# Who takes the remainders of h while the token lists are built: GpSimd or VectorE

## The chip, the cores and the metric

The kernel runs on one core of a Trainium2 chip. A core has a matrix engine (TensorE, "PE" in the profile, with its weight loads as "PEld"), VectorE ("DVE"), ScalarE ("ACT"), GpSimd ("POOL") and a queue for transfers (SyncE, "SP"). They run side by side and meet only at semaphores: an instruction can wait until a counter has reached a number, and can raise a counter when it ends. The metric is the device time of one execution in microseconds.

## What is computed

A transformer block on 16 sequences of 256 tokens, width 256, all in float32: attention with a residual sum, then a layernorm and a feed-forward part made of a shared two-layer network and a mixture of 8 experts. Each token goes to its two best experts, and an expert keeps at most 1280 token slots. Only the second half matters here:

```
z = xf @ proj_w.T + proj_b                       # routing logits, 4096 tokens x 8 experts
topk_w, topk_idx = top_k(softmax(log(sigmoid(z) + expert_bias)), 2)
kept_w, kept_pair = top_k(wmat, cap)             # the 1280 best slots of each expert
xe = xf[pair_tok[kept_pair]]                     # gather of the tokens' rows
h = gelu(einsum('ecd,ehd->ech', xe, fc1_w) + fc1_b)
oe = einsum('ech,edh->ecd', h, fc2_w) + fc2_b    # per expert
y = zeros.at[kept_tok].add(oe * kept_w)          # scatter-add
sh = gelu(xf @ sh1_w.T + sh1_b) @ sh2_w.T + sh2_b   # shared network, hidden width 1024
x = x + sh + y
```

## The kernel before

The program has three blocks in order: `attention`, `route_and_shared` (L1095 is where it ends), and `run_experts`. Between blocks all engines meet: none begins the next block before each has drained the last one. The change lies in `route_and_shared`, which does two things at once.

**The shared network** is 64 steps g = 0 to 63: 8 supertiles of 512 tokens (s = g // 8) times 8 chunks of the hidden width (j = g % 8). A step is `up(g)` on TensorE (six 512-column matmuls into a PSUM bank, L1462), two gelus on ScalarE (the high part of h in fp32r into `h_parts`, L1246, and h in float32 into `h_f`, L1249), one subtraction that gives the remainder of h, its low part (`h_parts[..., 1]` = `h_f` - high part), and `down(g)` on TensorE (twelve 256-column matmuls, L1490). Float32 accuracy comes from high and low parts. The counters are `h_filled` (up), `h_act` (gelus), `h_ready` (remainders) and `y_done` (down). `h_f` and the banks have two buffers: `up(g)` waits for `h_act` g-1, the gelus of g wait for `h_ready` g-1. `down(g)` waits for `h_ready` g+1. After a supertile VectorE runs `drain(s)`, which adds the result to `x_res`: for s >= 4 one add of the bias row (L1289) and two adds from PSUM (L1296); SP then writes the tiles out. `down` of supertile s waits for `drain(s-2)`.

Who makes the remainder is set by `SLOT_TURN`: GpSimd for the steps below it, in a loop (L1224), VectorE for the rest (L1453).

**Routing** runs on VectorE, with small products on TensorE at fixed places among the 128 half steps (half 2g is `up(g)`, half 2g+1 is `down(g-2)`). Its last part builds the token list. In 8 groups of 8 columns VectorE writes one-hot matrices with 24 `tensor_scalar` instructions a group (L1437 to L1439, bf16, from and to SBUF; two buffers, so group n waits for list product n-2 through `listed_part`), and TensorE multiplies each group in at the half steps of `HALF_LIST` (L1539, it waits for `hot`). When all 8 are in, VectorE turns the sum into the list `tok_of` (L1442 to L1444) and raises `listed`. GpSimd waits for `listed` after its own loop of remainders, and then issues 28 indirect transfers (`gather_tile`, L1088) which fetch the rows of the first expert tiles. 12 more follow in the next block, whose first transposes (L1847) need only rows of the 28.

Of the kernel before, what the change touches and what calls it, by code (L numbers as in the profile page):

```python
# [7 lines left out]
F32 = mybir.dt.float32  # L8
# [3 lines left out]
ALU = mybir.AluOpType  # L12
# [33 lines left out]
NS = NT // SUPER  # L46
# [1018 lines left out]
HALF_SUMS = (66, 69, 72)  # L1065
LIST_GROUP = 8
LIST_GROUPS = 2 * NT // LIST_GROUP
HALF_LIST = [82 + 5 * n // 2 for n in range(LIST_GROUPS)]
SLOT_TURN = 52


def route_consts():
# [19 lines left out]
def route_and_shared(nc, ctx0, dram, x_res, common, turn):  # L1092


    with ExitStack() as ctx:  # L1095
        def sb(name, shape, dt=F32):
            return ctx.enter_context(nc.sbuf_tensor(name, shape, dt))
# [15 lines left out]
        JC = SH // P  # L1113
# [11 lines left out]
        h_f = turn["w2_raw"].rearrange("p (n k) -> p n k", n=2)  # L1125
        HB = 4
        h_parts = sb("h_parts", [P, HB, 2, SUPER * P], F32R)
# [85 lines left out]
        def _(pool):  # L1213
# [6 lines left out]

            with pool.Fori(0, SLOT_TURN // HB) as r:
                for b in range(HB):
# [41 lines left out]
        def _(dve):  # L1264
            links = [0]

            def link(ins):

                links[0] += 1
                ins.then_inc(chain, 1)  # L1270
                dve.wait_ge(chain, links[0])
# [13 lines left out]
            def drain(s):  # L1285

                if s >= B2_EARLY:
                    xb = x_res[:, s * SUPER:(s + 1) * SUPER]
                    dve.tensor_tensor(xb, xb, b2_row[:, None, :].to_broadcast([P, SUPER, D]), ALU.add).then_inc(b2_late, 1)  # L1289
                    dve.wait_ge(b2_late, s - B2_EARLY + 1)  # L1290
                dve.wait_ge(y_done, (s + 1) * JC)
                if s < B2_EARLY:
                    dve.wait_ge(rsem["b2_added"], s + 1)
                for m in range(SUPER // 2):
                    t = s * SUPER + 2 * m
                    ins = dve.tensor_tensor(x_res[:, t:t + 2], acc[s % 2][m][:, :, :], x_res[:, t:t + 2], ALU.add)  # L1296
                ins.then_inc(acc_free, 1)
# [127 lines left out]
            dve.tensor_copy(low_f, low_u[:, :])  # L1425
            link(dve.tensor_copy(high_f, high_u[:, :]))

            drain(3)
            for n in range(LIST_GROUPS):
                if n >= 2:  # L1430
                    dve.wait_ge(listed_part, n - 1)
                if n == 5:
                    drain(4)
                for q in range(LIST_GROUP):
                    at = n * LIST_GROUP + q
                    t = at % NT
                    dve.tensor_scalar(hot_low[:, n % 2, q], iota[:, :], low_f[:, at:at + 1], None, ALU.is_equal)  # L1437
                    dve.tensor_scalar(hot_high[:, n % 2, q, 0], iota[:, 0:TILES], high_f[:, at:at + 1], token[:, 0:1], ALU.is_equal, ALU.mult)
                    ins = dve.tensor_scalar(hot_high[:, n % 2, q, 1], iota[:, 0:TILES], high_f[:, at:at + 1], tile_f[:, t:t + 1], ALU.is_equal, ALU.mult)  # L1439
                ins.then_inc(hot, 1)  # L1440
            dve.wait_ge(listed_part, LIST_GROUPS)
            link(dve.tensor_copy(list_f[:, :], bank_z[:, 0:TILES]))  # L1442
            link(dve.scalar_tensor_tensor(out=list_f[:, :], in0=bank_z[:, TILES:2 * TILES], scalar=float(P), in1=list_f[:, :], op0=ALU.mult, op1=ALU.add))
            dve.tensor_copy(tok_of[:, :], list_f[:, :]).then_inc(listed, 1)  # L1444


            dve.wait_ge(h_ready, SLOT_TURN)
            drain(5)
            for g in range(SLOT_TURN, NS * JC):
                if g % JC == 3:  # L1450
                    drain(g // JC - 1)
                dve.wait_ge(h_act, g + 1)
                dve.tensor_tensor(h_parts[:, g % HB, 1], h_f[:, g % 2], h_parts[:, g % HB, 0].bitcast(F32), ALU.subtract).then_inc(h_ready, 1)  # L1453
            drain(NS - 1)

        @block.tensor
        def _(pe):
# [38 lines left out]
            for half in range(2 * NS * JC):  # L1496
# [29 lines left out]
                if half in HALF_SUMS:  # L1526
# [6 lines left out]
                    pe.matmul(bank_r[:, :, :].rearrange("p a b -> p (a b)")[:, 0:E_N * NT], tri[:, 0, :], flat, start=True, stop=True).then_inc(summed, 1)  # L1533
                if half in HALF_LIST:

                    n = HALF_LIST.index(half)
                    pe.wait_ge(hot, n + 1)
# [441 lines left out]
```

## Time and profile before

| | us |
|---|---|
| time before, median of 3 runs | 883.14 (880.23 to 889.9) |
| the profiled execution, time | 884.49 |
| its span, first to last instruction | 882.7 |
| TensorE busy in the span | 782.2 (89%) |
| VectorE busy | 609.5 (69%) |
| GpSimd busy | 424.4 (48%) |
| mean granted TensorE clock, share of full | 0.951 |

Times in the profile are microseconds from the start of the span. "Busy" is the time in which an engine ran at least one instruction. A row of the timeline gives the start, the length, the engine, the line and operation, the names written and read, and in brackets how long the engine had stood idle before it and whose work ended that. A wait is put down to what came last. The attention block ends at about 378 us, the block of the shared network at about 610 us, the experts take the rest.

### The profile page before, as it was taken

Reading aid. Unit: us, or ns where it says so; the run is one execution under the profiler, and the core shown is the slowest. Engines: PE = TensorE matmul, PEld = TensorE weight load, DVE = VectorE, ACT = ScalarE, POOL = GpSimd, SP = SyncE. Lnnn points to the kernel's source line nnn. Section 1 sums busy time; section 2 is a strip of 40 time slices with the busy share of each in tenths; the row PEclk is TensorE's granted clock in tenths of the full one; section 3 lists DMA queues with packets and bytes.
Section 4 is the critical chain, followed back from the end, with each engine's and each line's share of the span. In section 5 each row is a group of like instructions: output and inputs, shape, how many; then the busy total and the mean of one; then the engine's idle time right before and its main releaser. Section 6 shows DMA issues by size and latency. Waiting matters only on the chain. (4 is left out here: it accounts for less than half of the span.)

```text
span 882.7 us, 16781 instructions
## 1 busy us (share of the span) xinstructions
PE 782.2 (89%) x6148; PEld 660.1 (75%) x6148; DVE 609.5 (69%) x1491; ACT 472.7 (54%) x775; POOL 424.4 (48%) x378
## 2 busy tenths in 40 slices
PE   2679999999999989679999977994999999999992
PEld 2566777777776756558888866894999998999992
DVE  4666788888886886548776799533657757767652
ACT  4237777677776656335444322442655655665650
POOL 6542333433232242044444422576487787777545
PEclk9879999999999988889999998997999999999997
DMA  6998968999879501000600000255563473543011
GB/s 157 142 116 123 127 109 120 118 122 123 114 108 147 75 3 50 1 11 1 218 25 25 1 25 25 90 110 120 109 128 54 102 130 54 107 112 76 2 10 17
DMA packets 68224, 72.91 MB, mean 83 GB/s; under 512 B 14720, under 2 KB 64163, under 8 KB 66995
## 3 DMA queue, kind: packets, MB, share of 16 engines
q1 hardware_dynamic: 52786, 56.31, 36.3%
q0 software_dynamic: 15360, 15.57, 11.8%
q8 instruction: 49, 0.80, 0.4%
q14 instruction: 29, 0.23, 0.1%
HBM read 32.76 MB, written 18.97 MB: 59 GB/s over the span
## 5 line engine op out<-in xcount | busy, mean ns | idle before, releaser
L727 DVE TENSOR_REDUCE row_max<-bankM 128x4 f32<-128x1024 f32 x128 | 156.8, 1225 | 61.9 <-PE bankM L872 59.1
L619 ACT ACTIVATE probs<-bankS 128x1024 f32<-128x1024 f32 x120 | 123.2, 1027 | 79.4 <-PE bankS L899 79.4
L1692 POOL DMA_INDIRECT out_dram<-y_w,tok x80 | 131.4, 1642 | 62.3 <-DVE y_w L1804 40.6
L1224 POOL TENSOR_TENSOR h_parts<-w_raw,h_parts 128x512 fp32r<-128x512 f32 x52 | 68.4, 1316 | 112.8 <-ACT w_raw L1249 112.8
L1734 ACT ACTIVATE e_h_hi<-e_bank_h,fc_b 128x384 fp32r<-128x384 f32 (+1 forms) x96 | 59.2, 617 | 104.4 <-PE e_bank_h L1836 104.4
L1246 ACT ACTIVATE h_parts<-bank_t,sh_b 128x512 fp32r<-128x512 f32 x64 | 44.1, 689 | 119.4 <-PE bank_t L1462 119.4
L1814 DVE TENSOR_TENSOR e_h_lo<-e_h_f,e_h_hi 128x384 fp32r<-128x384 f32 (+1 forms) x96 | 56.8, 599 | 71.2 <-ACT e_h_f L1737 71.2
L1490 PE MATMUL acc<-sh_hi,h_parts 128*128 128x256 f32 x512 | 105.8, 289 | 0.0
L1088 POOL DMA_INDIRECT xe<-rows_dram,tok_of x80 | 87.2, 1090 | 28.1 <-issue 22.1
L1882 PE MATMUL e_acc<-fc_hi,e_h_hi 128*128 128x256 f32 x320 | 92.8, 290 | 5.6 <-DVE e_h_lo L1814 5.6
L1882 PE MATMUL e_acc<-fc_hi,e_h_lo 128*128 128x256 f32 x320 | 90.4, 282 | 0.0
L1882 PE MATMUL e_acc<-fc_lo,e_h_hi 128*128 128x256 f32 x320 | 89.9, 281 | 0.0
L1490 PEld LDWEIGHTS acc<-sh_hi,h_parts 128*128 128x128 f32 x512 | 85.5, 194 | 2.2
L872 PE MATMUL bankM<-k_st,q_st 50*128 50x256 f32 x512 | 66.9, 341 | 17.6 <-DVE row_max L727 12.5
L872 PEld LDWEIGHTS bankM<-k_st,q_st 50*128 50x128 f32 x512 | 39.9, 193 | 47.0 <-DVE row_max L727 19.8
L1490 PE MATMUL acc<-sh_lo,h_parts 128*128 128x256 f32 x256 | 73.4, 287 | 0.0
L916 PE MATMUL bankV<-probs,v 128*32 128x256 f32 x1024 | 71.8, 400 | 0.1
L1836 PE MATMUL e_bank_h<-xeT_hi,fc_hi 128*128 128x384 f32 (+1 forms) x192 | 69.4, 362 | 2.5 <-DVE xeT_lo L1758 2.5
L1836 PE MATMUL e_bank_h<-xeT_lo,fc_hi 128*128 128x384 f32 (+1 forms) x192 | 69.0, 360 | 0.0
L1836 PE MATMUL e_bank_h<-xeT_hi,fc_lo 128*128 128x384 f32 (+1 forms) x192 | 68.9, 359 | 0.0
L1882 PEld LDWEIGHTS e_acc<-fc_hi,e_h_hi 128*128 128x128 f32 x320 | 60.3, 188 | 8.8 <-DVE e_h_lo L1814 7.8
L511 POOL TENSOR_TENSOR q_lo<-q_f,q_hi 128x512 fp32r<-128x512 f32 x16 | 20.4, 1273 | 88.4 <-DVE q_hi L721 88.4
(284 smaller groups left out, 2039.6 us busy)
## 6 DMA issues: line engine op xcount, KB each, us to landing
k_st<-k_hi SPq DMA_DIRECT2D x64, 128.0 KB
q_st<-q_hi SPq DMA_DIRECT2D x64, 128.0 KB, 4.3
scratch<-in_fcT_dram SPq DMA_DIRECT2D x8, 1024.0 KB, 5.7
x_res<-in_x_dram SPq DMA_DIRECT2D x16, 256.0 KB, 6.9
ctx_raw<-in_ctxT_dram SPq DMA_DIRECT2D x16, 256.0 KB, 7.1
k_st<-k_lo SPq DMA_DIRECT2D x32, 128.0 KB
q_st<-q_lo SPq DMA_DIRECT2D x32, 128.0 KB, 5.4
out_dram<-x_res SPq DMA_DIRECT2D x8, 512.0 KB, 3.2
```

The source lines that it names most:

```text
L619: act.activation(probs[:, at:at + 2], bankS[:, :, :, :], ACT.Exp, scale=float(DK) ** -0.5).then_inc(exp_done, 1)
L727: dve.tensor_reduce(row_max[:, :, :, pair].rearrange("r c p -> r p c"), bankM[:, :, :, :], AX_X, ALU.max).then_inc(m_free, 1)
L872: ins = pe.matmul(bankM[:, p, c], q[rows, pair, c * P:(c + 1) * P], k[rows, pair, :], start=True, stop=True)
L916: ins = pe.matmul(bankV[32 * j:32 * j + 32, g % 2], v1[b % V_RING][:, c, h], probs[:, h % 8, c], start=(c == 0), stop=(c == TOK_TILES - 1) ...
L1088: pool.indirect_dma_start(out=xe[:, t % XE_TILES, :], out_offset=None, in_=dram["rows"], in_offset=bass.IndirectOffsetOnAxis(ap=common["to ...
L1224: pool.tensor_tensor(h_parts[:, b, 1], h_f[:, b % 2], h_parts[:, b, 0].bitcast(F32), ALU.subtract).then_inc(h_ready, 1)
L1490: ins = pe.matmul(acc[s % 2][tt // 2][:, tt % 2], h_parts[:, g % HB, part, cols], w2[:, j], start=(j == 0 and q == 0 and tt % 2 == 0), sto ...
L1692: pool.indirect_dma_start(out=dram["out"].rearrange("b s d -> (b s) d"), out_offset=bass.IndirectOffsetOnAxis(ap=tok[m % 3][:, j:j + 1], a ...
L1734: act.activation(h_hi[b][:, 0:cols], bank_h[j % 2][:, 0:cols], ACT.Gelu, bias=b1[m // CH][:, j:j + 1])
L1814: dve.tensor_tensor(h_lo[b][:, 0:cols], h_f[j % 2][:, 0:cols], h_hi[b][:, 0:cols].bitcast(F32), ALU.subtract).then_inc(h_ready, 1)
L1836: ins = pe.matmul(out, lhs, rhs, start=start and k == 0, stop=stop and k == n - 1)
L1882: ins = pe.matmul(acc[m % 2][tt // 2][:, tt % 2], lhs[b][:, at], rhs[f][:, 1, wd], start=(j == 0 and q == 0 and tt % 2 == 0), stop=(j == J ...
```

## The change

`SLOT_TURN` goes from 52 to 40. GpSimd's loop ends after step 39. VectorE first waits until those 40 remainders are made (`h_ready` 40), then alternates: one group of the token list, then one remainder, for steps 40 to 47. The remainders of steps 48 to 63 follow after the list. `drain(4)` moves from ahead of group 5 to behind the remainder of step 45, `drain(5)` and `drain(6)` from ahead of steps 52 and 59 to behind steps 53 and 61. `HALF_LIST` was 82, 84, 87, 89, 92, 94, 97, 99 and is now 84, 86, 88, 90, 92, 94, 96, 98: every list product stands behind an `up`, one to a step.

```
-HALF_LIST = [82 + 5 * n // 2 for n in range(LIST_GROUPS)]
-SLOT_TURN = 52
+HALF_LIST = [84 + 2 * n for n in range(LIST_GROUPS)]
+SLOT_TURN = 40
...
+            def low_hidden(g):
+                dve.wait_ge(h_act, g + 1)
+                dve.tensor_tensor(h_parts[:, g % HB, 1], h_f[:, g % 2], h_parts[:, g % HB, 0].bitcast(F32), ALU.subtract).then_inc(h_ready, 1)
+
             drain(3)
+            dve.wait_ge(h_ready, SLOT_TURN)
             for n in range(LIST_GROUPS):
                 if n >= 2:
                     dve.wait_ge(listed_part, n - 1)
-                if n == 5:
-                    drain(4)
...
                 ins.then_inc(hot, 1)
+                low_hidden(SLOT_TURN + n)
+                if (SLOT_TURN + n) % JC == 5:
+                    drain((SLOT_TURN + n) // JC - 1)
...
-            dve.wait_ge(h_ready, SLOT_TURN)
-            drain(5)
-            for g in range(SLOT_TURN, NS * JC):
-                if g % JC == 3:
+            for g in range(SLOT_TURN + LIST_GROUPS, NS * JC):
+                low_hidden(g)
+                if g % JC == 5:
                     drain(g // JC - 1)
-                dve.wait_ge(h_act, g + 1)
-                dve.tensor_tensor(h_parts[:, g % HB, 1], h_f[:, g % 2], h_parts[:, g % HB, 0].bitcast(F32), ALU.subtract).then_inc(h_ready, 1)
             drain(NS - 1)
```

In the changed file the lines behind this place have other numbers: L1437 to L1439 became L1440 to L1442, the remainder on VectorE is L1430 (it was L1453), `up` is L1465, `down` L1493, the list product L1542. In the rows below `scratch` written from `iota` is a one-hot matrix, `w_raw` is `h_f`, and `acc` holds the output of `down`. VectorE's order where `drain(4)` stands, before the change (end of group 4, the drain, begin of group 5):

```order
L1437 TENSOR_SCALAR scratch<-iota,res_stats 128x128
L1438 TENSOR_SCALAR scratch<-iota,res_stats,token 128x80
L1439 TENSOR_SCALAR scratch<-iota,res_stats,tile_f 128x80
L1289 TENSOR_TENSOR x_res<-x_res,b_row 128x1024 [waits f_listed_part]
L1296 TENSOR_TENSOR x_res<-acc,x_res 128x512 [waits f_y,f_b2_late]
```

The same place now (end of group 5, the remainder of step 45, the drain, begin of group 6):

```order
L1442 TENSOR_SCALAR scratch<-iota,res_stats,tile_f 128x80
L1430 TENSOR_TENSOR h_parts<-w_raw,h_parts 128x512 [waits f_h_act]
L1289 TENSOR_TENSOR x_res<-x_res,b_row 128x1024
L1296 TENSOR_TENSOR x_res<-acc,x_res 128x512 [waits f_y,f_b2_late]
L1296 TENSOR_TENSOR x_res<-acc,x_res 128x512
L1440 TENSOR_SCALAR scratch<-iota,res_stats 128x128 [waits f_listed_part]
```

One remainder has come in behind the group, and the drain has moved behind it. VectorE's order from the list's end on, before:

```order
L1442 COPY list_f<-bank_z 128x80 [waits f_listed_part]
L1443 SCALAR_TENSOR_TENSOR list_f<-bank_z,list_f 128x80 [waits f_chain]
L1444 CAST tok_of<-list_f 128x80 [waits f_chain]
L1289 TENSOR_TENSOR x_res<-x_res,b_row 128x1024 [waits f_h_ready]
L1296 TENSOR_TENSOR x_res<-acc,x_res 128x512 [waits f_y,f_b2_late]
L1296 TENSOR_TENSOR x_res<-acc,x_res 128x512
L1453 TENSOR_TENSOR h_parts<-w_raw,h_parts 128x512 [waits f_h_act] x7
```

And now:

```order
L1430 TENSOR_TENSOR h_parts<-w_raw,h_parts 128x512 [waits f_h_act]
L1448 COPY list_f<-bank_z 128x80 [waits f_listed_part]
L1449 SCALAR_TENSOR_TENSOR list_f<-bank_z,list_f 128x80 [waits f_chain]
L1450 CAST tok_of<-list_f 128x80 [waits f_chain]
L1430 TENSOR_TENSOR h_parts<-w_raw,h_parts 128x512 [waits f_h_act] x6
```

The wait for GpSimd's last remainder stood behind the list and is now ahead of it; six remainders, not a drain, follow the list. TensorE's order at the first list product, before:

```order
L1462 MATMUL bank_t<-k_st,sh_hi 128x512 [waits f_h_act]
L1462 MATMUL bank_t<-k_st,sh_hi 128x512
L1462 MATMUL bank_t<-k_st,sh_lo 128x512
L1462 MATMUL bank_t<-k_st,sh_hi 128x512 x2
L1462 MATMUL bank_t<-k_st,sh_lo 128x512
L1539 MATMUL bank_z<-scratch 128x160 [waits f_hot]
L1539 MATMUL bank_z<-scratch 128x160 x7
L1490 MATMUL acc<-sh_hi,h_parts 128x256 [waits f_h_ready]
```

And the second list product now, which is typical of the rest:

```order
L1465 MATMUL bank_t<-k_st,sh_hi 128x512 [waits f_h_act]
L1465 MATMUL bank_t<-k_st,sh_hi 128x512
L1465 MATMUL bank_t<-k_st,sh_lo 128x512
L1465 MATMUL bank_t<-k_st,sh_hi 128x512 x2
L1465 MATMUL bank_t<-k_st,sh_lo 128x512
L1542 MATMUL bank_z<-scratch 128x160 [waits f_hot]
L1542 MATMUL bank_z<-scratch 128x160 x7
L1493 MATMUL acc<-sh_hi,h_parts 128x256 [waits f_h_ready]
```

The form is the same; the first product stands behind `up(42)` and not behind `up(41)`, the last behind `up(49)` with `down(47)` still to come, where it stood behind `down(47)`.

## Rows read from the trace of the kernel before

**Rows 1.** Busy time by stretch; columns: busy us (instructions) per engine, PEclk, DMA share, GB/s

```profile
508.29:558.49 50.20, 37.93 (x238) 33.31 (x237) 50.16 (x196) 12.75 (x21) 14.76 (x11) 0.90 0.07 22
558.55:601.77 43.22, 43.22 (x284) 39.31 (x284) 14.88 (x22) 17.74 (x28) 30.87 (x26) 1.00 0.56 116
601.77:610.30 8.53, 0.00 (x0) 0.01 (x1) 1.29 (x2) 0.00 (x0) 4.02 (x4) 0.71 0.53 160
610.30:882.70 272.40, 248.48 (x1696) 235.85 (x1696) 171.26 (x496) 145.31 (x272) 186.30 (x132) 0.96 0.40 75
```

**Rows 2.** Source view of the block's end: length ns min/median/max, start us

```profile
L1095 POOLq DRAIN  x1: 19457/19457/19457, 590.6 to 590.6; - x1
L1095 SPq DRAIN  x1: 7/7/7, 604.0 to 604.0; - x1
```

**Rows 3.** Timeline of GpSimd from its last remainder to its last gather in the block

```profile
564.91 1.29 POOL L1224 TENSOR_TENSOR h_parts<-w_raw,h_parts 128x512 fp32r<-128x512 f32 x1 [1.54 <-ACT w_raw L1249]
566.38 2.21 POOL L1088 DMA_INDIRECT xe<-rows_dram,tok_of  x1 [0.18 <-issue]
...
578.00 1.01 POOL L1088 DMA_INDIRECT xe<-rows_dram,tok_of  x1 [0.30 <-issue]
579.32 1.36 POOL L1088 DMA_INDIRECT xe<-rows_dram,tok_of  x1 [0.30 <-issue]
...
605.91 1.01 POOL L1088 DMA_INDIRECT xe<-rows_dram,tok_of  x1 [0.30 <-issue]
```

**Rows 4.** Waits of TensorE, 508 to 562 us: total, times, longest

```profile
PE bank_z L1539 <- DVE scratch L1439: 12.3, 5, 3.9
```

**Rows 5.** Timeline of VectorE in the list stage

```profile
508.45 1.35 DVE L1438 TENSOR_SCALAR scratch<-iota,res_stats,token 128x80 bf16<-128x80 bf16 x1
509.71 0.29 DVE L1439 TENSOR_SCALAR scratch<-iota,res_stats,tile_f 128x80 bf16<-128x80 bf16 x1
...
511.46 1.32 DVE L1439 TENSOR_SCALAR scratch<-iota,res_stats,tile_f 128x80 bf16<-128x80 bf16 x1
...
532.58 0.24 DVE L1437 TENSOR_SCALAR scratch<-iota,res_stats 128x128 bf16<-128x128 bf16 x1
...
537.83 1.21 DVE L1289 TENSOR_TENSOR x_res<-x_res,b_row 128x1024 f32<-128x1024 f32 x1
...
540.28 0.24 DVE L1437 TENSOR_SCALAR scratch<-iota,res_stats 128x128 bf16<-128x128 bf16 x1
```

**Rows 6.** Timeline of GpSimd in the list stage

```profile
508.46 1.30 POOL L1224 TENSOR_TENSOR h_parts<-w_raw,h_parts 128x512 fp32r<-128x512 f32 x1 [1.46 <-ACT w_raw L1249]
511.44 1.30 POOL L1224 TENSOR_TENSOR h_parts<-w_raw,h_parts 128x512 fp32r<-128x512 f32 x1 [1.69 <-ACT w_raw L1249]
```

**Rows 7.** Timeline of TensorE: list products 2, 3 and 5 of 0 to 7

```profile
527.61 0.73 PE L1539 MATMUL bank_z<-scratch 128*128 128x160 bf16 x8 [1.51 <-DVE scratch L1439]
...
533.30 0.91 PE L1539 MATMUL bank_z<-scratch 128*128 128x160 bf16 x8 [2.12 <-DVE scratch L1439]
...
547.16 1.10 PE L1539 MATMUL bank_z<-scratch 128*128 128x160 bf16 x8 [3.90 <-DVE scratch L1439]
```

**Rows 8.** Timeline of all engines where the list ends

```profile
557.19 1.30 DVE L1439 TENSOR_SCALAR scratch<-iota,res_stats,tile_f 128x80 bf16<-128x80 bf16 x1
...
558.55 0.73 PE L1539 MATMUL bank_z<-scratch 128*128 128x160 bf16 x8 [1.38 <-DVE scratch L1439]
...
559.07 0.71 PE L1462 MATMUL bank_t<-q_st,sh_hi 128*128 128x512 f32 x2
...
559.31 0.24 DVE L1442 COPY list_f<-bank_z 128x80 f32<-128x80 f32 x1 [0.82 <-PE bank_z L1539]
...
559.86 0.20 DVE L1444 CAST tok_of<-list_f 128x80 uint32<-128x80 f32 x1
```

**Rows 9.** Timeline of VectorE at the end of the block

```profile
598.79 0.69 DVE L1453 TENSOR_TENSOR h_parts<-w_raw,h_parts 128x512 fp32r<-128x512 f32 x1 [2.14 <-ACT w_raw L1249]
599.40 1.22 DVE L1289 TENSOR_TENSOR x_res<-x_res,b_row 128x1024 f32<-128x1024 f32 x1
601.87 1.29 DVE L1296 TENSOR_TENSOR x_res<-acc,x_res 128x512 f32<-128x512 f32 x2 [1.25 <-PE acc L1490]
```

## The prediction

> **What bounds the kernel now.** The chain of work that ended last runs through the experts alone, whose 272.4 us the change does not touch [rows 1]. So the question is when that block may begin: at 610.30 us. I read the busy time by stretch first, to see who works up to that point. TensorE ends the shared network at 601.77 and then stands still for 8.53 us; VectorE's last adds end at 603.16 [rows 9]; SP has arrived at the meeting of the engines at 604.0 [rows 2]. GpSimd is the last: its 28th gather ends at 605.91 + 1.01 = 606.92 [rows 3], and its drain, which began at 590.6 and took 19.46, ends at 610.06, 3.1 us after that gather [rows 2]. The next block's first instructions come 0.24 us later. So the gathers decide the block's end, and they begin at 566.38.
>
> Why so late? The list is ready at 559.86 + 0.20 = 560.06 [rows 8], but GpSimd still has its remainders to make, the last of which ends at 566.20 [rows 3]. That is 6.1 us of queue, not of list. And the list itself is late because VectorE is busy for 50.16 of the 50.20 us from its first list instruction to its last [rows 1], while TensorE waits for it, 12.3 us in five waits [rows 4].
>
> The third reading is why VectorE takes 50.2 us. A column of the list is three instructions; where nothing disturbs them, nine columns take 537.83 - 532.58 = 5.25 us, 0.583 each [rows 5]. 64 columns are 37.3 us, `drain(4)` is 540.28 - 537.83 = 2.45 us. The other 10.4 us are stretched instructions: 0.29 us becomes 1.35 or 1.32, exactly where GpSimd starts a remainder (508.45 beside 508.46, 511.46 beside 511.44) [rows 5, 6]. Each costs VectorE about 1.04 us, and 37.3 + 2.45 + 10 x 1.04 = 50.15 says that there were ten of them: the timeline of the stage shows ten such rows among GpSimd's remainders.
>
> **The change, part by part.**
>
> *Later start of the list.* VectorE now waits for GpSimd's remainder of step 39. The last remainder, at 564.91, is step 51; twelve rows back stands 508.46, which ends at 509.76 [rows 3, 6]. The list starts at 509.8 and not at 508.29: +1.5 us. Until then nothing differs.
>
> *Remainders among the groups.* GpSimd has nothing to do after step 39 until the list is there, so I take all ten stretches as gone: -10.4 us. VectorE gets a remainder behind each group; from one to the next instruction that is 599.40 - 598.79 = 0.61 us [rows 9], and seven lie ahead of the end of group 7: +4.3 us. `drain(4)` is in the stage before and after. So the last one-hot instruction ends at 509.8 + 37.3 + 4.3 + 2.45 + 0.1 (the end of a pipelined instruction) = 553.9, where it was 558.49 [rows 8]. The unknown is the stretch: bounds are 0 and 1.04 us a remainder, and I take 0, since all rows above 1.2 us there stand beside a row of GpSimd and a group without one has none.
>
> *Does TensorE hold VectorE up?* A period on VectorE is 8 x 0.583 + 0.61 = 5.28 us. TensorE needs in it one `up`, one `down` and one list product. From 558.55 to 601.77 it was busy throughout with a list product (0.52 us), 14 `up` and 16 `down` [rows 1, 8]: 42.7 / 30 = 1.42 us for one. So 2 x 1.42 + 0.52 = 3.4 us, and TensorE waits about 1.7 us each time, just ahead of the list product. `low_hidden(g)` needs the gelus of `up(g)`, which stands two list products earlier; VectorE does not wait for it. Behind the waiting list product stand `down` and the next `up`, and they have 1.7 us to spare.
>
> *The clock.* After TensorE had stood idle for 2.12 and 3.90 us the next list product ran slower, 0.91 and 1.10 us; after 1.51 us it took 0.73 [rows 7]. The granted clock in the stage was 0.90 of full [rows 1], so it fell to the lower level (1.2 GHz) for short times. A gap of 1.7 lies between these. If it falls, TensorE loses about 1.5 us in that period (3.4 becomes 4.9), still under 5.28, so it costs nothing, except behind the last product. There the longer gap ahead of product 6 (1.7 + 2.45 for the drain) leads to a slow period, which fills the gap ahead of product 7, so I expect full clock after it: cost 0, bound 1.5 us.
>
> *The end of TensorE.* Product 7 begins at 554.0 and ends at 554.5. One `down` more than before is still to come: 17 + 14 = 31 halves of 1.42 = 44.1 us, so it ends at 598.7 (it was 601.77). VectorE's final adds end 1.39 us later (603.16 - 601.77), SP arrives 0.9 us after that (604.0), and the next block starts 0.24 us later: 598.7 + 2.5 = **601.2**.
>
> *The gathers.* From the last one-hot instruction to `tok_of` it is 560.06 - 558.49 = 1.57 us [rows 8], the remainder of step 47 fits into the wait for product 7, and GpSimd begins 0.2 us later: 555.7. From the first to the end of the 28th it is 606.92 - 566.38 = 40.5 us [rows 3]. Gathers that overlap a remainder on VectorE take up to 1.36 us against 1.01 [rows 3]; three more remainders fall into them now, +0.6. Then 3.1 and 0.24: 555.7 + 41.1 + 3.4 = **600.2**. That is 1.0 us before TensorE's side, so TensorE's side decides.
>
> The moved drains cost nothing: `drain(6)` behind step 61 takes 2.45 us, and the next gelu comes 2.83 us after the last one; `down(56)` needs `drain(5)`, three steps earlier.
>
> **The sum.** The experts begin at 601.2 and not at 610.3, 9.1 us earlier: 884.49 - 9.1 = **875.4 us**. The profiled execution lies 1.35 us above the median of the runs (883.14), so 874 would be as good a reading against that; I keep 875.4.
>
> **The rivals.**
>
> *The experts also start warmer.* TensorE stood idle for 8.53 us before them at a granted clock of 0.71, now only for 2.5. If the clock is still full, the first transposes and products gain 1 to 3 us: 872 to 874. Against it: 2.12 us of idle time were enough once [rows 7].
>
> *The gathers still decide.* They now run beside the 1 MB load of the expert weights, which SP issues with the last list product, and beside more remainders. If each takes 0.2 us longer (1.65 for 1.45), that is +5.6: start at 605.8, 880.0 us. It decides from 1.0 us in all, 0.04 a gather. Against it: TensorE's stretch shows DMA engines busy for only 0.56 of it [rows 1]. The Trainium skill's page "SBUF — State Buffer" (section "Who interferes with whom") says that a VectorE instruction with two SBUF inputs contends with GpSimd's reads and not with its writing of descriptors (the latter it calls inferred); by that a gather would not be stretched at all, which the 1.36 us row here does not bear out, and the gathers would end 0.6 us before my figure.
>
> *The stretch does not come from GpSimd.* Then the eight remainders cost and nothing is won: list end at 553.9 + 8.3 = 562.2, TensorE's end at 607.0, start at 609.5, 883.7 us. Against it: each stretched row stands beside one of GpSimd's.
>
> *Slower.* VectorE and TensorE could run by turns: if a group could start only when TensorE had done the list product, `down` and `up` behind the last one, a period would be 5.28 + 3.4 = 8.7 us, eight of them 27 us more: 902 us. The gain is gone from 9.1 / 8 = 1.1 us more a period (6.4) and it is 1% slower from 7.5. Against it: group n waits only for product n-2, and two gelu buffers lie between.
>
> **How the numbers follow.** Chances: my forecast 0.66 (873.5 to 877.5), warmer start 0.08, gathers 0.12, no gain from the stretch 0.08, slower 0.06. 1% is 8.8 us, about what a measurement of this kernel can tell from no change, and my forecast lies astride of it: 0.43 of its 0.66 above it, with the warmer start 0.51 for faster by over 1%. The other 0.23 with the gathers and the lost stretch make 0.43 for within 1%, and 0.06 is for slower. The range reaches from the warm start, read against the median, to the gathers' case with one more microsecond: 871 to 881.
>
> **What would show it.** Right: no one-hot instruction above 1.2 us, a group and a remainder every 5.3 us, last one-hot at 554, first gather at 556, TensorE's end near 599, start of the experts at 601, and the last to drain SP or VectorE, not GpSimd. Wrong: stretched instructions without GpSimd beside them, waits of VectorE for `h_act` or `listed_part`, a slow clock behind the last list product, or GpSimd's drain again as the last.

## The result, and the profile after

| | before | after |
|---|---|---|
| median of the timed runs, us | 884.42 (880.23 to 889.9, 4 runs) | 872.72 (871.47 to 875.02, 4 runs) |
| ratio after / before | | 0.9876, 95% interval 0.984 to 0.9911 |
| span of the profiled execution, us | 882.7 | 869.9 |
| granted TensorE clock, mean | 0.951 | 0.956 |

A second series of runs gave 877.05 against 882.69 us, a ratio of 0.9927 (0.9905 to 0.995). Both series are used below.

Windows of the profile after, cut where [rows 1] cuts before: from VectorE's first list instruction to the last list product, on to TensorE's end, the idle time, the experts. Columns: window, then busy us (instructions) of PE, PEld, DVE, ACT and POOL, granted clock, DMA share, GB/s.

```profile
504.70:549.22 44.52, 33.10 (x220) 27.97 (x218) 44.48 (x203) 11.39 (x18) 0.00 (x0) 0.92 0.07 23
549.22:593.86 44.64, 44.64 (x297) 40.73 (x296) 17.59 (x27) 19.01 (x30) 31.27 (x28) 1.00 0.60 131
593.86:596.39 2.53, 0.01 (x1) 0.03 (x1) 1.29 (x2) 0.01 (x1) 0.00 (x0) 0.96 0.00 0
596.39:869.90 273.51, 249.12 (x1696) 236.24 (x1696) 171.98 (x496) 145.08 (x272) 185.75 (x132) 0.96 0.41 77
```

VectorE's list stage takes 44.52 us where it took 50.20, though it now makes remainders too; GpSimd does nothing in it. TensorE's idle time at the end is 2.53 us, not 8.53.

The timelines of VectorE, TensorE and GpSimd (start, length, engine, line, operation, idle time before it and its releaser). VectorE:

```profile
504.70 0.25 DVE L1440 TENSOR_SCALAR scratch<-iota,res_stats 128x128 bf16<-128x128 bf16 x1 [1.39 <-POOL h_parts L1224]
...
519.94 0.69 DVE L1430 TENSOR_TENSOR h_parts<-w_raw,h_parts 128x512 fp32r<-128x512 f32 x1
525.21 0.69 DVE L1430 TENSOR_TENSOR h_parts<-w_raw,h_parts 128x512 fp32r<-128x512 f32 x1
...
536.36 1.22 DVE L1289 TENSOR_TENSOR x_res<-x_res,b_row 128x1024 f32<-128x1024 f32 x1
```

TensorE, list products 2, 5, 6 and 7 of 0 to 7, and its first instruction in the experts:

```profile
520.08 0.73 PE L1542 MATMUL bank_z<-scratch 128*128 128x160 bf16 x8 [1.62 <-DVE scratch L1442]
...
535.91 0.73 PE L1542 MATMUL bank_z<-scratch 128*128 128x160 bf16 x8 [1.61 <-DVE scratch L1442]
543.63 1.25 PE L1542 MATMUL bank_z<-scratch 128*128 128x160 bf16 x8 [4.07 <-DVE scratch L1442]
549.22 0.73 PE L1542 MATMUL bank_z<-scratch 128*128 128x160 bf16 x8
...
596.39 1.94 PE L1850 MATMUL e_bank_t<-ident,xe 128*128 128x128 f32 x8 [2.53 <-PEq L1095]
```

The same first instruction of the experts in the kernel before:

```profile
610.32 1.94 PE L1847 MATMUL e_bank_t<-ident,xe 128*128 128x128 f32 x8 [8.55 <-PEq L1095]
```

GpSimd, its last remainder, the first and the last gather of the block:

```profile
503.38 1.29 POOL L1224 TENSOR_TENSOR h_parts<-w_raw,h_parts 128x512 fp32r<-128x512 f32 x1 [1.54 <-ACT w_raw L1249]
551.67 1.40 POOL L1088 DMA_INDIRECT xe<-rows_dram,tok_of  x1 [47.00 <-DVE tok_of L1450]
...
590.16 1.01 POOL L1088 DMA_INDIRECT xe<-rows_dram,tok_of  x1 [0.30 <-issue]
```

Source view of the block's end (durations in ns, then the start in us), the answer to [rows 2]:

```profile
L1095 POOLq DRAIN  x1: 20237/20237/20237, 574.1 to 574.1; - x1
...
L1095 SPq DRAIN  x1: 7/7/7, 596.1 to 596.1; - x1
```

GpSimd's drain ends at 574.1 + 20.24 = 594.3, SP arrives at 596.1: TensorE's side is now the last, and GpSimd has 1.8 us to spare.

**A measure that leaves the rest out.** The last instruction that both kernels have in common is GpSimd's remainder of step 39. It ended at 509.76 us before and at 503.38 + 1.29 = 504.67 us after, although no instruction ahead of it was changed. I therefore compare, in each execution, the stretch **M** from that end to the experts' first instruction on TensorE: 610.32 - 509.76 = 100.56 before, 596.39 - 504.67 = 91.72 after. The difference is 8.8 us. The two spans differ by more, 882.7 - 869.9 = 12.8 us: 5.1 us lie ahead of M, where nothing was changed, and the experts took 1.1 us longer, not shorter.

### The profile page after: what moved, and what is told of

The parts are those of the page before. It is cut to its first block and busy times, and to the rows that moved or that the text cites. A ratio compares the mean times of both kernels' runs of the same rounds, so it can differ in the third digit from the quotient of the medians.

```text
span 869.9 us, 16763 instructions
## 1 busy us (share of the span) xinstructions
PE 780.8 (90%) x6148; PEld 658.0 (76%) x6148; DVE 607.1 (70%) x1503; ACT 471.9 (54%) x775; POOL 406.6 (47%) x366
## 5 line engine op out<-in xcount | busy, mean ns | idle before, releaser
L1246 ACT ACTIVATE h_parts<-bank_t,sh_b 128x512 fp32r<-128x512 f32 x64 | 44.1, 689 | 116.6 <-PE bank_t L1465 86.3
L1493 PE MATMUL acc<-sh_hi,h_parts 128*128 128x256 f32 x512 | 104.8, 287 | 0.0
L1493 PEld LDWEIGHTS acc<-sh_hi,h_parts 128*128 128x128 f32 x512 | 84.2, 191 | 2.3 <-POOL h_parts L1224 0.2
L1224 POOL TENSOR_TENSOR h_parts<-w_raw,h_parts 128x512 fp32r<-128x512 f32 x40 | 52.3, 1308 | 70.8 <-ACT w_raw L1249 70.8
L872 PE MATMUL bankM<-k_st,q_st 50*128 50x256 f32 x512 | 67.1, 342 | 17.1 <-DVE row_max L727 12.8
L1493 PE MATMUL acc<-sh_lo,h_parts 128*128 128x256 f32 x256 | 72.7, 284 | 0.0
```

Source lines behind the costliest of these rows:

```text
L872: ins = pe.matmul(bankM[:, p, c], q[rows, pair, c * P:(c + 1) * P], k[rows, pair, :], start=True, stop=True)
L1224: pool.tensor_tensor(h_parts[:, b, 1], h_f[:, b % 2], h_parts[:, b, 0].bitcast(F32), ALU.subtract).then_inc(h_ready, 1)
L1493: ins = pe.matmul(acc[s % 2][tt // 2][:, tt % 2], h_parts[:, g % HB, part, cols], w2[:, j], start=(j == 0 and q == 0 and tt % 2 == 0), sto ...
```

## The experiments

Theory A is the prediction's: the one-hots are stretched by GpSimd's remainders, and the gathers queue behind the last of them; both go, and VectorE alone sets the pace of the list stage. M of every run:

| run | end of step 39's remainder | experts begin | M | timed ratio to before |
|---|---|---|---|---|
| before | 509.76 | 610.32 | 100.56 | 1 |
| before_again | 509.07 | 609.70 | 100.63 | |
| before_third | 508.11 | 609.64 | 101.53 | |
| after | 504.67 | 596.39 | 91.72 | 0.9876 |
| after_again | 508.28 | 600.20 | 91.92 | 0.9927 (0.9905 to 0.995) |
| after_third | 506.34 | 597.85 | 91.51 | |
| hand_over_48 | 510.24 | 604.07 | 93.83 | 0.993 (0.9909 to 0.9951) |
| gathers_tied_52 | 507.30 | 603.76 | 96.46 | 0.9941 (0.9911 to 0.997) |
| dummy_remainders | 508.85 | 606.02 | 97.17 | 0.9976 (0.9955 to 0.9997) |
| old_list_places | 513.80 | 606.24 | 92.44 | |
| drain4_behind_list | 509.01 | 599.32 | 90.31 | 0.9892 (0.986 to 0.9924) |
| scalar_one_hots | 511.00 | 591.10 | 80.10 | 0.9789 (0.9764 to 0.9815) |
| both_edits | 507.36 | 586.57 | 79.21 | 0.9759 (0.9714 to 0.9804) |

### The two kernels again

No edit. 

> The unchanged kernel before, for a second profile. In the profile of the changed kernel the part that the change does not touch (up to the end of GpSimd's remainder of step 39) ended 5.1 us earlier (504.7 against 509.8), which my prediction did not have. Theory A (that part varies from execution to execution by some us): the end of that remainder lies anywhere from 503 to 511 here, and from there to the experts' first instruction it is 100.5 us again, within 0.7. Theory B (the code before that place runs faster in the changed program): it stands at 509 to 510.5 again, and in the repeat of the changed kernel at 504 to 505.5.

> The changed kernel as it is, timed in five rounds and profiled once more. Theory A: from the end of GpSimd's remainder of step 39 to the experts' first instruction 91.7 us again, within 0.7, 8.8 less than before, and a ratio of about 1 - 9/883 = 0.990 (0.986 to 0.993). Theory B (the other 3 us of the measured 11.7 belong to the change): ratio 0.987 or below and an early end of the untouched part again.

> The kernel before once more, for the length of the experts' block alone, measured from its first TensorE instruction to the span's end. It was 272.4 and 271.0 us in two executions, and 273.5 and 276.5 in two of the changed kernel, whose experts are the same program. Theory A (chance: the 1 MB weight loads meet other transfers at random, in either kernel): the block of this run may well be longer than 273, and the changed kernel's may be shorter. Theory B (the change gives back 1 to 5 us there, since everything behind the block's start meets the transfers in another phase): 271 to 272.5 again here, 273.5 or more in the changed kernel's run beside it. From the remainder of step 39 to the experts' start: 100.5 +- 0.7 us by both.

> The changed kernel once more, for the experts' block, beside the kernel before on the same chip. Theory A (chance): anywhere from 271 to 277 us. Theory B (given back by the change): 273.5 us or more, with 7 us or more from the issue of the second weight load within the block to its first use on ScalarE, where the kernel before has 5.9 to 6.2. From the remainder of step 39 to the experts' start: 91.7 +- 0.7 us by both, and last to drain SP again.

M repeats within 0.4 us for the kernel after, whereas step 39's end lies anywhere from 504.7 to 508.3 us. Over all runs of the table it lies between 504.7 and 513.8 us, on both sides of the kernel before. So the 5.1 us by which the first profile after ended step 39 earlier are within the variation of the part that was not touched, and I count them as no gain.

The third execution before missed its range by 0.3 us: 101.53. Its timeline has eleven stretched one-hots, not ten. In the first profile one remainder of GpSimd fell beside `drain(4)` and was itself the longer one, 1.96 us; in the third it came before the drain and stretched a one-hot. First the row of the first profile, then the two rows of the third:

```profile
538.23 1.96 POOL L1224 TENSOR_TENSOR h_parts<-w_raw,h_parts 128x512 fp32r<-128x512 f32 x1 [5.82 <-ACT w_raw L1249]
```

```profile
535.76 1.40 DVE L1438 TENSOR_SCALAR scratch<-iota,res_stats,token 128x80 bf16<-128x80 bf16 x1
535.84 1.29 POOL L1224 TENSOR_TENSOR h_parts<-w_raw,h_parts 128x512 fp32r<-128x512 f32 x1 [5.07 <-ACT w_raw L1249]
```

One stretch more, M longer by 0.9 to 1.0 us: that fits the price of 1.04 us for each, met by accident in one execution.

### One half of the change at a time

*Hand the remainders over only behind the list*, from the kernel before:

```diff
-SLOT_TURN = 52
+SLOT_TURN = 48
...
             dve.wait_ge(h_ready, SLOT_TURN)
-            drain(5)
```

> The kernel before with one edit: GpSimd makes the remainders up to step 47, VectorE takes over right behind the list; nothing is put among the groups, the list products stay where they were. It keeps most stretches and takes GpSimd's queue of remainders away. Theory A (two gains, queue and stretch, of which either alone leaves the other side as the bound): two stretches fewer, the list ends 2.1 us earlier, the gathers begin 0.2 us behind it; the experts start 92.5 to 93.5 us after the remainder of step 39 (before 100.5, changed kernel 91.7): 7 to 8 us of the gain, ratio 0.991. Rival (the stretches are what counts): 98.4 us, 2.1 us of gain, ratio 0.998.

M is 93.83, 6.7 us less than before, just above the range. Eight of the ten stretches are still there, as expected, but the first gather starts when the list is ready and not behind GpSimd's last two remainders, steps 50 and 51:

```profile
558.04 0.73 PE L1538 MATMUL bank_z<-scratch 128*128 128x160 bf16 x8
560.49 1.42 POOL L1088 DMA_INDIRECT xe<-rows_dram,tok_of  x1 [14.72 <-DVE tok_of L1444]
```

*Hold the gathers back until step 51's remainder*, from the kernel after:

```diff
+            pool.wait_ge(h_ready, 52)
             pool.wait_ge(listed, 1)
```

> The changed kernel with one wait more: GpSimd may begin its gathers only when the remainder of step 51 is made, as before the change, though VectorE makes it. The list stage is untouched. Theory A (half of the gain is that the gathers no longer stand behind the remainders): in the changed kernel that remainder ended 6.2 us after the gathers began (557.7 against 551.7 us), and GpSimd's drain had 1.8 us to spare, so the experts start 4.4 us later: 96.1 us after the remainder of step 39 (changed kernel 91.7 and 91.9, before 100.6), GpSimd's drain the last; ratio to before 0.995 to 0.997. Rival (the start of the gathers does not matter, TensorE's chain carries the gain): 91.8, no change.

M is 96.46. The block's end shows GpSimd last again, at 583.5 + 19.96 = 603.5, five microseconds behind SP:

```profile
L1095 POOLq DRAIN  x1: 19958/19958/19958, 583.5 to 583.5; - x1
...
L1095 SPq DRAIN  x1: 7/7/7, 598.5 to 598.5; - x1
```

Freeing the gathers (and two of the ten stretches with them) gives 6.7 of the 8.8 us, and freeing the one-hots alone 4.1. The two don't add up, since the later of two paths sets the block's end. The gathers hold the second version back. In the first it is the list and TensorE's halves behind it: SP arrives at 603.8 there and GpSimd's drain ends at 583.2 + 19.89 = 603.1. The timed runs do not tell that first version (876.79 us) from the whole change in the same series (877.05): the two lines that hand the remainders over at step 48 bring most of the gain, and only M shows the other 2 us.

*GpSimd makes a subtraction that nobody needs, beside each group*, from the kernel after. The output is unchanged; the operands are buffers that are free by then:

```diff
+            for g in range(SLOT_TURN, SLOT_TURN + LIST_GROUPS):
+                pool.wait_ge(h_act, g + 1)
+                pool.tensor_tensor(idle_out, idle_in, idle_in, ALU.subtract).then_inc(idle_done, 1)
+                pool.wait_ge(idle_done, g - SLOT_TURN + 1)
             pool.wait_ge(listed, 1)
```

> The changed kernel, and GpSimd makes eight subtractions of the same form and size (128x512, two inputs in SBUF) into a free buffer that nobody reads, at the pace of steps 40 to 47, while VectorE builds the list. Nobody waits for them. Theory A (GpSimd's instruction stretches the one of VectorE that it meets, by 1.04 us): eight instructions of 1.3 us appear, the list stage takes 44.1 + 8.3 = 52.4 us, and the experts start 8.3 us later, 100.0 us after the remainder of step 39; ratio to the kernel before 0.998. Rival (the stretches before had another cause, such as the PSUM drain, the clock or the semaphores): none appears, the time stays that of the changed kernel, 0.989.

This is the test of cause, and it speaks for Theory A, with a smaller size than expected: seven one-hots are stretched again, where the rival had none. M is 97.17, 5.3 to 5.7 us above the three executions after, and the timed gain shrinks to a quarter of a per cent. All engines, around one of them:

```profile
522.81 0.30 DVE L1447 TENSOR_SCALAR scratch<-iota,res_stats,tile_f 128x80 bf16<-128x80 bf16 x1
523.39 1.11 DVE L1447 TENSOR_SCALAR scratch<-iota,res_stats,tile_f 128x80 bf16<-128x80 bf16 x1
523.42 1.04 POOL L1229 TENSOR_TENSOR xT<-xT 128x512 fp32r<-128x512 f32 x1 [5.04 <-ACT w_raw L1254]
524.79 0.29 DVE L1447 TENSOR_SCALAR scratch<-iota,res_stats,tile_f 128x80 bf16<-128x80 bf16 x1
```

The one-hot beside it ends 0.04 us behind GpSimd's subtraction, and so it is with each of the other six. The size was missed: a subtraction with one and the same input twice took 1.04 us, not 1.29, so a stretch cost 1.11 - 0.29 = 0.82 us. The eighth (547.77) fell beside `drain(4)` and stretched no one-hot. Seven of 0.82 are 5.7 us, and the last one-hot ends 49.8 us behind step 39's remainder, where it was 44.2. So the subtraction alone brings the stretch back. What the two engines share in SBUF, a port or something else, this run does not tell.

### What the smaller edits are worth

*List products at their old places* (one to every 2.5 half steps), from the kernel after:

```diff
-HALF_LIST = [84 + 2 * n for n in range(LIST_GROUPS)]
+HALF_LIST = [82 + 5 * n // 2 for n in range(LIST_GROUPS)]
```

> The changed kernel with the list products at the half steps of before (82, 84, 87, ... 99). Theory A (VectorE sets the pace, the places do nothing but set when the last product may run): the last product stands behind down(47), which needs the remainder of step 47, so the list is ready 1.75 us later; GpSimd's side has 1.8 us to spare and TensorE does the same work: the experts start 91.8 to 92.6 us after the remainder of step 39. Rival (the new places are part of the gain): more than 93.5.

M is 92.44 in one execution, in the range: the new places are worth 0.5 to 0.9 us at most, not clear of the 0.4 us by which M varies. The list is ready 1.85 us later than in the first profile after, measured from step 39, and GpSimd's spare time takes that up.

*`drain(4)` behind the list*, from the kernel after:

```diff
-                if (SLOT_TURN + n) % JC == 5:
-                    drain((SLOT_TURN + n) // JC - 1)
...
                 low_hidden(g)
+                if g == SLOT_TURN + LIST_GROUPS:
+                    drain(4)
```

> The changed kernel with drain(4) moved out of the list stage, behind the list and the remainder of step 48. Theory A (VectorE's time in the list stage is what TensorE waits for, 1:1, until the next wait takes over): the list ends 2.45 us earlier, and down(48) then waits for the drain, which gives 1.1 us back: the experts start 90.4 us after the remainder of step 39, 1.4 less than in the changed kernel; TensorE has no 4 us gap and no slow list product. In time 0.15%, under what the runs can tell. Rival (down(48) waits for all of it): 91.8 or more.

M is 90.31. The 4.07 us wait ahead of product 6 and its slow clock are gone, and every product takes 0.73 us:

```profile
545.50 0.73 PE L1542 MATMUL bank_z<-scratch 128*128 128x160 bf16 x8 [1.59 <-DVE scratch L1442]
550.76 0.73 PE L1542 MATMUL bank_z<-scratch 128*128 128x160 bf16 x8 [1.60 <-DVE scratch L1442]
...
555.48 0.36 PE L1493 MATMUL acc<-sh_hi,h_parts 128*128 128x256 f32 x1 [1.05 <-DVE x_res L1296]
```

Product 7 begins 41.75 us behind step 39's remainder and not 44.55: the drain's 2.45 us and what the slow clock had cost. M gained only 1.2 to 1.6 us of that, since TensorE later waits 1.05 us for the bank `acc`, which the late drain empties (last row), as Theory A expected.

### Is VectorE all that bounds the list stage?

In the kernel after TensorE still waits 1.6 of each 5.28 us. The one-hots' third instruction goes to ScalarE, which scales the second one's output by `tile_f` (divided beforehand by the weight that is already in it; that division and ScalarE's loop, written out for two supertiles, are not shown):

```diff
                     dve.tensor_scalar(hot_high[:, n % 2, q, 0], ...)
-                    ins = dve.tensor_scalar(hot_high[:, n % 2, q, 1], ...)
-                ins.then_inc(hot, 1)
+                ins.then_inc(hot_dve, 1)
...
+            def copy_hot(n):
+                act.wait_ge(hot_dve, n + 1)
+                for q in range(LIST_GROUP):
+                    t = (n * LIST_GROUP + q) % NT
+                    ins = act.activation(hot_high[:, n % 2, q, 1], hot_high[:, n % 2, q, 0], ACT.Identity, scale=tile_f[:, t:t + 1])
+                ins.then_inc(hot, 1)
```

> The changed kernel, and ScalarE writes the third of the three one-hot matrices of each column (the first one times the ratio of the two weights), eight instructions behind each pair of gelus in the list stage; VectorE writes two. Theory A (the list stage is bound by VectorE's instructions, TensorE has 1.6 us of every 5.3 to spare): VectorE's period falls from 5.28 to 8 x 0.373 + 0.65 = 3.65 us, which is close to TensorE's own 3.4; the stage is 12.5 us shorter, the last product waits about 1.5 us for ScalarE: the experts start 81 us after the remainder of step 39 (79.5 to 84), ratio to before 0.979 to 0.984. Rival (ScalarE becomes the bound: two gelus of 0.6 and eight copies of more than 0.35 us): 85 to 89, ratio 0.985 to 0.99.

M is 80.10, another 11.6 us less than in the kernel after, and the time 864.52 us. TensorE waits 0.53 us ahead of product 0 (the next expectation calls it product 1) and 2.04 us ahead of product 6; the others come as soon as it has done its halves, about 3.5 us apart. Products 1 and 2, and eight of ScalarE's copies, which take 2.1 us:

```profile
520.75 0.73 PE L1557 MATMUL bank_z<-scratch 128*128 128x160 bf16 x8
...
524.27 0.73 PE L1557 MATMUL bank_z<-scratch 128*128 128x160 bf16 x8
```

```profile
522.10 2.11 ACT L1242 ACTIVATE scratch<-scratch,tile_f 128x80 bf16<-128x80 bf16 x8
```

*Both edits*, ScalarE's third and `drain(4)` behind the list: 

> The two edits that helped, together: ScalarE writes the third part of the one-hots, and VectorE's drain(4) stands behind the list. In the version with ScalarE's one-hots TensorE waited only twice for the list, 0.53 us ahead of product 1 and 2.04 us ahead of product 6, the latter because drain(4) holds VectorE for 2.45 us. Theory A (TensorE is what bounds the stage there, the drain is its last hole): product 6 comes without a wait, the products stand every 3.45 us and the last one at about 541.5 by that run's scale, 30.5 us after the remainder of step 39. From the end of that remainder to the experts' first TensorE instruction it is 80.10 - 2.0 = 78.1 us (77.5 to 78.8), ratio about 0.977. Rival: the drain moved behind the list delays the remainders of steps 49 and on, TensorE waits for them there, and the 2 us come back: 80.1 us, ratio 0.979. A third: GpSimd's gathers become the last, since they begin no sooner than list plus copy: then the stretch is between the two and GpSimd's drain ends after SP's.

M is 79.21, 0.9 us less and not 2.0. Product 6 comes without a wait, as Theory A had it, but part of the gain comes back a little later, as its rival had it, by another wait than the rival named: as in drain4_behind_list, TensorE waits for the bank `acc` that the late drain empties:

```profile
542.74 0.36 PE L1508 MATMUL acc<-sh_hi,h_parts 128*128 128x256 f32 x1 [1.15 <-DVE x_res L1310]
```

This is the fastest kernel of the study, 862.56 us (ratio 0.9759), though its interval does not tell it from the one with ScalarE's one-hots alone.

### Does the change give time back in the experts?

The experts' program is the same everywhere, yet its length in the first profile after was 273.5 us and before 272.4 [rows 1], and the second after had 276.5. The last two runs of the kernels were made to settle it. From the experts' start to the span's end:

| kernels | us |
|---|---|
| before, three executions | 272.4, 271.0, 271.3 |
| after, three | 273.5, 276.5, 271.2 |
| hand_over_48, drain4_behind_list, old_list_places, both_edits | 271.6, 271.6, 272.3, 271.0 |
| dummy_remainders, gathers_tied_52, scalar_one_hots | 277.4, 277.6, 276.6 |

The five long ones have longer waits of ScalarE for the experts' 1 MB weight loads: 3.4 to 6.7 us in all, against 1.2 to 2.7 us in the eight others. Waits of ScalarE (total us, times, longest) in dummy_remainders, and in the third execution after:

```profile
ACT fc_hi L1725 <- DMA scratch<-in_fcT_dram: 6.7, 3, 3.1
```

```profile
ACT fc_hi L1720 <- DMA scratch<-in_fcT_dram: 1.8, 2, 1.3
```

The same kernel ran with 271.2 and with 276.5 us, so this is no necessary consequence of the change (Theory B of those runs falls, as three other versions that carry it are short as well). That all three executions of before are short, and five of the other ten are not, leaves open whether the odds have changed; what delays a load in one execution and not in another wasn't found.

## Why the prediction was right

The prediction was 875.4 us, by a gain of 9.1 in M. M fell by 8.6 to 10.0 us, over all pairs of three executions after and three before. The two timed series, 872.72 and 877.05 us, lie on either side of it and in the range of 871 to 881. They are 11.7 and 5.6 us below their own series of the kernel before, so how near one of them comes to 875.4 is partly luck; the first lies just outside the narrow range of 873.5 to 877.5. Whether the gain is over 1%, to which the prediction gave 0.51, is not settled either: 0.9876 says so and 0.9927 does not. The mechanism is what held. By its own steps:

- **Later start of the list (+1.5).** Right: VectorE waits 1.39 us for GpSimd's remainder and starts at 504.70, 0.03 us behind its end.
- **Ten stretches gone (-10.4).** Right, and GpSimd's subtraction is shown to be the cause: no one-hot above 0.31 us in the three executions after, seven stretches back with the dummies, and M 1 us longer in the execution of before that had eleven.
- **Remainders among the groups (+4.3), a period of 5.28 us.** Right: 525.21 - 519.94 = 5.27.
- **TensorE waits about 1.7 us each time and the clock does not fall.** Right for products 2 to 5: 1.58 to 1.62 us, and every product behind such a wait takes 0.73. Product 0 had no wait and product 1 had 0.95. Behind the 4.07 us of product 6 it fell (1.25 us), as expected.
- **Product 7 at full clock and without loss (cost 0, bound 1.5).** A small miss: TensorE's slow time reached into the next period and it came to product 7 without waiting, 44.55 us after step 39's remainder, where 554.0 - 509.8 = 44.2 was predicted. It cost 0.4 us. The slow period was taken as 4.9 us of work, from no row that was named; from product 6 to product 7 TensorE worked 5.6 us (549.22 - 543.63) at a granted clock of 0.57, and 5.8 and 4.9 us in the other two executions. With 4.9, in the third, product 7 came at 44.2.
- **TensorE's 31 halves and the tail.** Right: from product 7 to the end 44.64 us (0.52 + 44.1 predicted), then 2.53 (2.5).
- **The gathers, 1.0 us ahead of TensorE's side.** Right in the order, both terms off: the first gather began 551.67 - 550.73 = 0.94 us after `tok_of` and not 0.2. The 0.2 was read where GpSimd was busy up to it; in each of the nine executions where it stood waiting for the list it was 0.93 to 0.98. From the first to the end of the 28th took 39.5 us, not 41.1: the first gather alone took 1.40 us and not 2.21, since it no longer starts beside `drain(5)`'s add with two SBUF inputs. So GpSimd had 1.8 us to spare.
- **The rivals.** The turn-by-turn case did not occur: VectorE waited for TensorE nowhere in the list loop. The gathers decide only if they are held back (gathers_tied_52). The warm start happened in some executions: the experts' first eight transposes took 1.06 us in the third execution after, 1.94 in the first two. Later transposes, 18 to 20 us into the block, then started 1.3 us sooner (18.43 against 19.73 and 19.80 us behind the experts' start); in the three executions before they stood at 18.85 to 19.10, so against these the warm start is worth 0.4 to 0.7 us, and without it the kernel after is 0.6 to 0.9 us later there. M leaves this out.

What the prediction did not foresee was the size of the variation outside the change: step 39's end moved by up to 9 us between executions and the experts' length by up to 6.6, each as large as the effect.

## What to carry to other kernels

Two engines that work in SBUF at the same time can hold each other up: look for short instructions that now and then take as long as another engine's instruction beside them, count them, and compare that with what it costs to move the other engine's work behind them. Then ask which engine sets the pace afterwards: here it was VectorE with one-hots, and moving a third of them to ScalarE, which was busy for 11.4 of the 44.5 us, was worth more than the whole change (11.6 against 8.8 us of M). Where two executions of one kernel differ by as much as the effect, measure from the last instruction that both versions share to the first one behind the change.

## What the runs showed of the hardware

- The stretch lasts until GpSimd's subtraction ends: 0.29 us became 1.35 beside 1.30, and 1.11 beside 1.04. In all 46 stretched rows of five executions (before, before_again, before_third, hand_over_48, dummy_remainders) the one-hot ends 0.03 to 0.06 us behind it. VectorE's instruction with two SBUF inputs (`drain(4)`'s first) was not stretched; there GpSimd's took 1.96 us in place of 1.30. The Trainium skill's page "SBUF — State Buffer" (section "Who interferes with whom") says that a `tensor_scalar` can enter the modes that use the ports shared with GpSimd, and that then the engine which issues first holds them for its whole instruction and the other is blocked. The trace agrees with the blocking, by the 1.11 us above. It does not show who issued first, since VectorE's row often begins up to 0.08 us ahead of GpSimd's, and no run shows the mode.
- Gathers that started beside a VectorE instruction with two SBUF inputs took longer than the 1.00 to 1.01 us of most others: 1.36 us beside a remainder (579.32 before), 2.21 beside `drain(5)`'s add before, 1.94 beside `drain(4)`'s in drain4_behind_list.
- A GpSimd subtraction 128x512 f32 took 1.04 us with the same input twice and 1.29 with two. The buffers differed too.
- No list product was slow behind a TensorE wait of up to 1.9 us here. After waits of 2.0 to 2.6 us the product behind took 0.73, 0.80, 0.91, 1.23 or 1.25 us, after 3.4 us 0.73 (before_third, hand_over_48), 0.80 (before) and 1.25 (before_again), after 3.9 to 4.9 always 1.10 to 1.25: between these the length of the one wait does not decide.
- GpSimd's first gather began 0.93 to 0.98 us behind the VectorE instruction that released it; behind a piece of its own work, with the list long ready, it started after 0.18 us. Waking by a semaphore is not the whole price: before, its last remainder began 0.08 us behind the gelu that released it (564.91 and 564.83). What fills the rest is not shown.
